# Two-layer state-space vision block on eight cores: the middle stage's rounds reordered, first scan loads moved ahead, and x and the output kept channels first

**Trace summary.** The page is one execution under the profiler, slowest core; times in us unless marked ns, Lnnn a source line. Parts: engine busy times, 40 slices in busy tenths (PEclk is TensorE's granted clock), DMA queues, the critical chain, the costliest instruction groups (busy, mean ns, idle before and its releaser), DMA issues. The chain is left out here.

```text
span 2312.6 us, 29978 instructions; the slowest of 8 cores (2270.2 to 2312.6 us)
## 1 busy us (share of the span) xinstructions
PE 1818.1 (79%) x10116; PEld 785.7 (34%) x10116; DVE 1665.7 (72%) x1339; ACT 1219.2 (53%) x2051; POOL 1473.5 (64%) x754
## 2 busy tenths in 40 slices
PE   6997899999998856777667776647788888687777
PEld 3544677644443322222212111102222222233425
DVE  2675555511144546888989999889999998987994
ACT  3654344323555737766756666545555544443542
POOL 1555677600000227977978988778988887976983
PEclk9998899999999878878887877767988998876978
DMA  3223323200111156666565565676566567657563
GB/s 103 58 60 91 89 79 78 58 27 14 41 34 41 56 122 167 166 163 178 162 167 154 152 177 151 176 154 147 131 159 154 131 166 176 152 137 169 140 154 88
DMA packets 147939, 278.76 MB, mean 121 GB/s; under 512 B 30246, under 2 KB 79506, under 8 KB 147788
## 3 DMA queue, kind: packets, MB, share of 16 engines
q1 hardware_dynamic: 147788, 276.83, 47.0%
HBM read 205.18 MB, written 71.57 MB: 120 GB/s over the span
## 5 line engine op out<-in xcount | busy, mean ns | idle before, releaser
L1922 POOL TENSOR_TENSOR SC<-SC,BRS 128x1024 f32<-128x1024 f32 x384 | 901.1, 2358 | 239.5 <-PE PY L713 123.3
L1771 DVE TENSOR_TENSOR_SCAN SC<-SC,CR,PU 128x1024 f32<-128x1024 f32 x245 | 575.0, 2347 | 67.7 <-ACT SC L1132 37.3
L713 PE MATMUL PU<-PTS,SELB 128*128 128x512 bf16 x658 | 239.0, 451 | 336.9 <-DVE SC L1771 312.4
L1132 ACT ACTIVATE SC<-SC,A 128x1024 f32<-128x1024 f32 x329 | 375.2, 1142 | 139.5 <-DMA SC<-dld 139.4
L1548 DVE TENSOR_TENSOR PU<-PU,BRS 128x1024 f32<-128x1024 f32 x329 | 398.0, 1210 | 50.8 <-PE PU L713 50.5
L713 PE MATMUL PY<-SC,CB 128*32 128x256 f32 x3072 | 285.5, 454 | 2.4 <-ACT YS L1132 2.4
L713 PEld LDWEIGHTS PU<-PTS,SELB 128*128 128x128 bf16 x658 | 53.4, 104 | 533.4 <-issue 525.8
L1771 DVE TENSOR_TENSOR_SCAN SC<-SC,PU 128x1024 f32<-128x1024 f32 x84 | 192.1, 2287 | 39.9 <-ACT SC L1132 30.7
L1891 POOL TENSOR_TENSOR RB<-RB,BRS 96x504 f32<-96x504 f32 x8 | 10.0, 1250 | 284.5 <-ACT BRS L1132 284.5
L713 PE MATMUL PB<-RA,PX 96*128 96x512 f32 x288 | 169.8, 680 | 0.6 <-ACT SC L1132 0.6
L1551 DVE SCALAR_TENSOR_TENSOR T<-RA,V,T 128x512 f32<-128x512 f32 x96 | 106.4, 1108 | 62.9 <-POOL T L1825 60.4
(11 more groups left out here) (297 smaller groups left out, 3221.7 us busy)
## 6 DMA issues: line engine op xcount, KB each, us to landing
SC<-dld SPq DMA_DIRECT2D x192, 512.0 KB, 5.7
BRS<-bcd SPq DMA_DIRECT2D x64, 512.0 KB, 9.2
PTS<-ptd SPq DMA_DIRECT2D x288, 64.0 KB, 4.2
ptd<-RA SPq DMA_DIRECT2D x22, 576.0 KB, 4.3
yd<-YS SPq DMA_DIRECT2D x96, 128.0 KB, 3.7
tkd<-RB SPq DMA_DIRECT2D x32, 230.0 KB, 3.9
RA<-tkd SPq DMA_DIRECT2D x32, 230.0 KB, 2.6
RA<-tkd SPq DMA_DIRECT2D x64, 115.0 KB, 2.6
```

Source lines behind the costliest of these rows:

```text
L713: return nc.tensor.matmul(out, w, x, start=start, stop=stop, skip_group_check=True)
L1132: return ac.activation(out, in_, f, **kw)
L1771: v.tensor_tensor_scan(h, a, x, 0.0 if first else K.CR[:, gi:gi + 1], MUL, ADD).then_inc(S["s_scan"], 1)
L1922: po.tensor_tensor(K.HC[:, w % NHC, :], K.H[:, w % NH, :], K.BR[:, (w // 24) % NBR, 1, w % 2, :], MUL).then_inc(S["s_mulC"], 1)
```

**Starting point.**

- three runs, us: 2351.48, 2303.34, 2406.11 (median 2351.48)
- the profiled execution, us: 2314.44; span of its slowest core 2312.6
- span of the cores, us: 2270.2 to 2312.6, granted clock 0.861 to 0.883
- busy: PE, DVE, ACT, POOL, us: 1818.1, 1665.7, 1219.2, 1473.5
- DMA: 278.76 MB, mean 121 GB/s

**Computes.**

```python
# layer 0, x: (8, 64, 64, 192) f32
xl, z = split(einsum('bhwc,dc->bhwd', x, W_in))             # 384 each
xc = silu(depthwise3x3(xl) + conv_b)
xs = stack([xc in row order, xc in column order])
y = scan over 4096 positions, 2 directions, 32 states, heads of 64
out = x + einsum('bhwd,cd->bhwc', y * silu(z), W_out)
out = out + W2(silu(W1(out) + b1)) + b2                     # 192 -> 768 -> 192
# layer 1, on halves of 96 channels
xl, xr = out[..., :96], out[..., 96:]
xl_out = relu(conv1x1(relu(bn(conv3x3(relu(bn(conv3x3(bn(xl)))))))))
xi, z = split(einsum(ln(xr), in_proj_w))                    # 192 each
xi = silu(depthwise3x3(xi) + conv2d_b)
dt, B, C = x_proj(xs4)                                      # 4 directions, 16 states
delta = softplus(dt_proj(dt) + bias)
h = exp(delta * A) * h + (delta * u) * B;  y = sum_n h * C  # scan over 4096
xr_out = out_proj(ln(y of the 4 directions + D * u) * silu(z))
result = interleave(xl_out, xr_out) + out                   # channels 2c and 2c+1
```

**Modification.** The reordering, in the list of steps:

```diff
-EARLY, LATE_TAPS = 4, 5
+EARLY, LATE_TAPS = 6, 5
+PAIR = [0] + [p for q in range(1, 8) for p in (2 * q, 2 * q - 1)] + [15]
     def gate_and_mlp(self):
         yield from self.step("c.begin")
-        yield from self.woven(8, "c.load", "c.gate", "c.outp", "c.mlp", "c.mlp2", "e.ln", "e.inproj", None, "e.conv")
+        yield from self.step("c.load", 0)
+        self.steps.append(("e.begin", 0, 0))
+        for r in range(-1, 11):
+            for name, strip_, *which in (
+                    ("c.outp", r, 0, 1), ("c.gate", r + 1, 0, 1, 2, 3), ("e.conv", r - 3, 0, 1), ("c.mlp2", r - 1, 0, 1, 2),
+                    ("e.conv", r - 3, 2, 3), ("c.mlp2", r - 1, 3), ("e.conv", r - 3, 4, 5, 6), ("c.mlp2", r - 1, 4), ("c.mlp", r, 0, 1),
+                    ("e.ln", r - 1, 0, 1), ("c.mlp", r, 2), ("e.conv", r - 3, 7), ("e.ln", r - 1, 2, 3), ("c.load", r + 2, 0),
+                    ("c.mlp", r, 3), ("e.ln", r - 1, 4), ("c.mlp", r, 4), ("e.conv", r - 3, 8), ("c.mlp", r, 5),
+                    ("e.inproj", r - 1, 0, 1, 2, 3)):
...
-    first += listed(Order.layer0) + mlp[:mlp_end] + [("f.begin", 0, 0)]
...
+    first += listed(Order.layer0) + mlp[:ready] + merged(mlp[ready:ends], listed(Order.drive, 0)) + [("s.first", 0, 0)]
+    first += mlp[ends:] + [("f.begin", 0, 0)]
+
+    spans = {"f.project": (0, 1.5), "f.steps": (1.5, 4), "f.soft": (4, 7), "f.drive": (7, 9), "f.rest": (9, 16)}
+    streams = [([step for step in listed(Order.drive, s) if step[0] == name], 10.5 * (s - 1) + a, 10.5 * (s - 1) + b)
+               for s in range(1, 16) for name, (a, b) in spans.items()]
...
+        shared = itertools.cycle((2, NP))
...
+                elif step[0][0] in "abce" and n < begun:
+                    bank = turn = (turn + 1) % NPRE
+                elif step[0] == "e.ln" and n < last_c:
+                    bank = NP + 1
                 elif step[0][0] in "abce":
-                    bank = turn = (turn + 1) % NPRE
+                    bank = turn = next(shared)
                 else:
-                    bank = min(range(NP), key=free_from.__getitem__)
+                    bank = min(range(2 if n < last_c else NP), key=free_from.__getitem__)
```

The first loads, on SyncE's queue, issued ahead of the last convolution strips; the partner tiles get a second buffer and are fetched one group earlier:

```diff
+    def s_first(_, p):
+        sp.wait_ge(*X.at("e_p", 32))
+        sp.wait_ge(*X.at("zo0", 64))
+        fetch_bc(0)
+        sp.wait_ge(*X.at("zo1", 64))
+        fetch_pt(0)
+        sp.wait_ge(*X.at("half", 13, "e"))
+        fetch_de(0)
+        fetch_pt(1)
+        for j in range(1, ND):
+            fetch_de(j)
...
         if u == 0 and p == 0:
             X.take_over(sp, "e")
-            fetch_bc(0)
-            for n in range(NPT):
-                fetch_pt(n)
-            for n in range(ND):
-                fetch_de(n)
-            fetch_partner(0)
+            for n in range(2):
+                fetch_partner(n)
```

Channels first, for x and the output (the host transposes); the left half adds its residual in stage d and is stored at once, and the right half alone is left for stage h:

```diff
-        dma(K.XI[:, i % 2, :, :], xv[i], f"xin{i % 2}")
+        dma(K.XT[:, i % 2, :, :], A["x"][:, :, strip(i)].rearrange("k p n -> p k n"), f"xin{i % 2}")
-            for q in range(4):
-                t = pe.transpose(pb[0:96, q * 128:(q + 1) * 128], K.XI[:, i % 2, q, hh * 96:(hh + 1) * 96], K.IDENT)
-            act(K.XT[:, i % 2, hh, :], X.bank(("a.turn", i, 0), hh)[0:96, :], ACT.Copy).then_inc(S["a_xT"], 1)
-            dma(K.xTd[:, :, strip(i)].rearrange("k p n -> p k n"), K.XT[:, i % 2, :, :], f"xt{i % 2}")
...
+            po.tensor_tensor(t, t, K.X2[:, i % 2, :], ADD).then_inc(S["d_res"], 1)
-            dma(K.xld[:, strip(i)], K.T1[0:96, i % 2, :], f"xlo{i % 2}")
+            dma(A["out"][0, :, strip(i)], K.T1[0:96, i % 2, :], f"xlo{i % 2}")
...
-        mm(o[:, 0::2], K.LEFT[i % 2][:, s_], K.IDENT[0:96, 0:96], p % 2 == 0, False)
-        mm(o[:, 0:96], K.RES[i % 2][0][:, s_], K.IDENT[0:96, 0:96], False, False)
-        mm(o[:, 96:192], K.RES[i % 2][1][:, s_], K.IDENT[0:96, 0:96], False, False)
-        for j in range(2):
-            mm(o[:, 1::2], K.GATE[i % 2][:, strip(j)][:, s_], K.WPB[:, j * 96:j * 96 + 96], False, False)
+        mm(pb, K.IDENT[0:96, 0:96], K.RES[i % 2], True, False)
+        for j in range(2):
+            mm(pb, K.WPB[:, j * 96:j * 96 + 96], K.GATE[i % 2][:, strip(j)], False, False)
```

More of the change, by code:

```diff
@@ L91 @@
 NDL = 5
+PAIR = [0] + [p for q in range(1, 8) for p in (2 * q, 2 * q - 1)] + [15]
+TURN_OF = [PAIR.index(p) for p in range(16)]
 NTK, AHEAD = 10, 4
@@ L114, in parts @@
         "e.begin": [TURN] * 2, "e.ln": [TURN] * 5, "e.inproj": [TURN] * 4, "e.conv": [TURN] * 9,
-        "f.begin": [TURN], "f.project": [TURN] * 2 if i % 2 == 0 else [],
+        "f.begin": [TURN], "f.project": [TURN] * 2 if PAIR[i % 16] % 2 == 0 else [],
+        "f.put": [TURN] * 2, "s.first": [TURN],
         "f.steps": [TURN] * 4, "f.soft": [TURN] * 4, "f.drive": [TURN] * 2, "f.rest": [TURN] * 6,
         "g.mean": [TURN] * 4, "g.var": [TURN] * 3,
-        "h.gates": [TURN] * 3, "h.base": [TURN] * 4, "h.final": [TURN] * 5,
+        "h.gates": [TURN] * 3, "h.base": [TURN], "h.final": [TURN] * 2,
     }[name]
+STAGES = ("f.project", "f.steps", "f.soft", "f.drive", "f.rest", "f.put")
 class Order:
@@ L169, in projection @@
         yield from self.step("a.begin")
-        yield from self.woven(8, "a.load", "a.turn", "a.project")
+        yield from self.woven(8, "a.load", "a.project")
     def convolution(self):
@@ L176, in gate_and_mlp, with drive @@
         yield from self.step("c.begin")
-        yield from self.woven(8, "c.load", "c.gate", "c.outp", "c.mlp", "c.mlp2", "e.ln", "e.inproj", None, "e.conv")
-    def steps_and_drive(self):
-        yield from self.woven(16, None, "f.project", "f.steps", "f.soft", "f.drive", "f.rest")
+        yield from self.step("c.load", 0)
[7 more added lines that the diff above has]
+                    ("e.inproj", r - 1, 0, 1, 2, 3)):
+                if 0 <= strip_ < 8:
+                    for p in which:
+                        self.steps.append((name, strip_, p))
+                        yield TURN
+            if r == 0:
+                self.steps.append(("e.begin", 0, 1))
+    def drive(self, s):
+        for name in STAGES:
+            yield from self.step(name, s)
     def left_half(self):
@@ L208, in merged @@
         return [(x, y)[w][n] for _, w, n in sorted(at)]
[L210 to L217, removed]
+    mlp = listed(Order.gate_and_mlp)
+    ready, ends = mlp.index(("c.outp", 7, 1)) + 1, mlp.index(("e.inproj", 7, 3)) + 1
     rows, conv = listed(Order.projection), listed(Order.convolution)
@@ L223, in order @@
     first = rows[:ahead] + [step for _, step in sorted(at)]
-    first += listed(Order.layer0) + mlp[:mlp_end] + [("f.begin", 0, 0)]
[L225 to L231, removed]
+    first += listed(Order.layer0) + mlp[:ready] + merged(mlp[ready:ends], listed(Order.drive, 0)) + [("s.first", 0, 0)]
[3 more added lines that the diff above has]
+               for s in range(1, 16) for name, (a, b) in spans.items()]
+    streams += [([("f.put", s, p)], 10.5 * (s - 1) + 13 + 3.5 * p, 10.5 * s) for s in range(1, 16) for p in range(2)]
+    streams.append((listed(Order.left_half), 176, 310))
     at = [((u + p / 3, 0, 0), ("s", u, p)) for u in range(NU + LAG + 1) for p in range(3)]
     for w, (steps, begin, end) in enumerate(streams):
-        at += [((begin + (end - begin) * n / len(steps), 1 + w, n), step) for n, step in enumerate(steps)]
+        at += [((begin + (end - begin) * n / len(steps), min(1 + w, 4), n), step) for n, step in enumerate(steps)]
     for i in range(8):
@@ L290, in emptied @@
         return [("taps", 2 * i + p // 4 + 1)]
-    if name == "f.project" and i % 2 == 0 and p < 2:
-        return [("f_xd", i + p + 1)]
+    if name == "f.project" and p < 2:
+        return [("f_xd", PAIR[i] + p + 1)]
     if name == "f.steps" and p < 4:
@@ L298, in emptied @@
         return [("act_copy", 2 * BY_POOL[m + 2] + p + 1)]
-    if name == "h.base" and p in (0, 2):
-        return [("h_copy", 2 * i + p // 2 + 1)]
+    if name == "h.base":
+        return [("h_copy", i + 1)]
     return []
@@ L356 @@
         "ys0": {"s": 768}, "ys1": {"s": 768},
-        "gy": {"s": 96}, "pa": {"s": 16 * 72},
+        "gy": {"s": 96}, "pa0": {"s": 16 * 36}, "pa1": {"s": 16 * 36},
         "tok0": {"h": 64}, "tok1": {"h": 64},
-        **{f"hx{j}": {"h": 192} for j in range(2)}, "ho0": {"h": 64}, "ho1": {"h": 64}}
+        **{f"hx{j}": {"h": 64} for j in range(2)}, "ho0": {"h": 64}, "ho1": {"h": 64}}
 SETUP = {"xin0": 16, "xin1": 16, "weights": 16, "b_act": 2, "b_dve": 14}
@@ L387, in take_banks @@
         free_from = [0] * NP
+        begun = place[("f.project", 0, 0)]
+        last_c = max(n for n, step in enumerate(steps) if step[0][0] == "c")
+        shared = itertools.cycle((2, NP))
         for n, step in enumerate(steps):
@@ L395, in take_banks @@
                     bank = NPRE
-                elif tail and step[0][0] == "e":
+                elif step[0][0] == "e" and (tail and n < begun or n > last_c):
                     bank = turn = NP + (turn - NP + 1) % 2
```

(127 more changed lines are left out.)

150 lines of the change are left out of this document (66 added, 84 removed), and 4 rows, old and new, of the table SHARED.

**Predicted.** VectorE was taken to bound layer 1's scan, so the gain had to come from starting it sooner. Terms 22 + 8 + 17 + 8 + 5 - 10 + 5 + 4 = 59 us, 50 kept from 2314: 2264 us, range 2215 to 2320.

**After the run.** The changed kernel takes 2207.01 us (median of four runs, 2201.48 to 2210.04). The kernel before, with one more run beside them, takes 2328.52 us (2303.34 to 2406.11). The profiled execution took 2208.73 us with a span of 2207.0 us on its slowest core.

What follows compares the result with a forecast made beforehand.

Steps and rivals of the forecast that it cites:

- What bounds: Layer 1's scan, from about 850 us on: bound by VectorE, whose two main operations stay, so gain needs an earlier start.
- First loads, 22 us: Ahead of layer 1's scan: issuing its first loads under the last convolutions takes about 22 us off.
- Two convolution strips off TensorE, 17 us: Ahead of layer 1's scan: 20 matmuls of two records each leave TensorE, 17 us; VectorE and GpSimd have room.
- Closer rounds, 5 us, less 10 us for the narrow banks: Middle stage: closer rounds shorten the drain, perhaps 5 us; only two banks serve it, which may give 10 us back.
- 8 us for step tile 1: The second step tile's matmuls move into the scan, saving some 8 us and putting nothing on VectorE.
- A second buffer for the partner tile hardly matters, since TensorE is not the scan's bound: In the scan: a second partner buffer hardly matters, as TensorE is not its bound; no gain was counted.
- First stage, 5 us for the transposes: First stage: TensorE isn't the limit everywhere; 64 transposes and their 16 evictions gone give 5 us.
- First units of the scan, 8 us: From 875 to 900 us VectorE does 12 of 25 us; loads in hand early should save some 8 us.
- Tail, 4 us: At the end: the same matmul columns remain, with fewer loads, giving 4 us.
- The way to a slower kernel: Middle: narrow banks and VectorE taps idle TensorE a quarter of 325 us, costing 81 us: 2340 us; over 2% slower, chance 0.06.
- Rounding: Whole kernel: the terms summed to 59 us, of which 50 were kept.

**Why the prediction got the direction right and the size too small.**

The main cause of the outcome is that the middle stage, from the end of layer 0's scan to the start of layer 1's, got 56.6 us shorter (425.6 to 369.0 us on the slowest cores; 57.3 us between the medians of the eight cores, whose stretches sum to the 97 us that the kernel gained). Three parts of the change carry it: each, undone alone, makes the stage longer again. The changed kernel with one part undone at a time, and what its middle stage then took over the 369.0 us; the last column is what the median over the eight cores grew by:

| undone | middle stage, us | more | whole kernel, us (changed: 2207.0) | middle stage, more by medians |
|---|---|---|---|---|
| closer rounds and the step tile within them | 391.3 | 22.3 | 2229.9 | 25.0 |
| convolution strips off TensorE (6 back to 4) | 387.6 | 18.6 | 2226.6 | 20.8 |
| first loads under the last convolutions | 385.6 | 16.6 | 2223.1 | 19.3 |

The eight cores of the changed kernel take 364.0 to 369.0 us for this stage, and those of the three others 383.9 to 393.8, so each part, in its one trace, stands clear of the scatter between cores. The parts sum to 57.5 us on the slowest cores, close to the 56.6 us gained, but to 65.1 us for 57.3 between the medians. So they overlap by some 8 us, or something else in the change costs as much; the close sum is partly luck.

Point by point:

- **The forecast was faster, 2264 us; measured 2207.0 us, 8 us below the low end of the range (2215).** Forecast were 50 us less, measured 97. The forecast counted from the profiled 2314 us, and 0.9577 of that is 2216 us, at the low edge of the range.
- **What bounds.** I said that VectorE bounds layer 1's scan, that the change leaves its work alone, and that the gain comes from an earlier start. That held: VectorE's busy time is 1668.9 us after 1665.7, and the scan starts 74.3 us sooner (795.0 for 869.3 us), three quarters of the gain.
- **First loads, 22 us.** Measured 16.6 us of the stage (19.3 between the medians), 16 us of the kernel. The whole gap was counted as removable; 7.7 of the 23.8 us of the wait for the first input tile stay. I had this term a little too large.
- **Two convolution strips off TensorE, 17 us.** Measured 18.6 us of the stage, of which 16.3 us are TensorE's busy time. I took 60 records (entries of the trace) in 25 us from a stretch in which TensorE never paused, and two records for each f32 matmul; 40 records are then 16.7 us. A record shows 592 ns and more in the profile, which would be 23.7 us for 40; a good part is overlap, so the count in a full stretch is the better price. (The Trainium skill, "FP8 and Floating Point Precision", TensorE Precision Notes, has true FP32 as 4 passes through the array. If a pass takes a cycle for each of 512 columns at 2.4 GHz, I estimate 0.85 us from it; two records here take 0.83 us.)
- **Closer rounds, 5 us, less 10 us for the narrow banks; 8 us for step tile 1.** The step on the rounds failed by its size, and with the 10 us for the two PSUM banks left to the end of the stage it had the wrong sign: forecast was a net loss of 5 us. Undoing the rounds, the narrow banks and the earlier merging of step tile 0 (the first of the tiles that hold the scan's step sizes) cost 22.3 us of the stage: TensorE's idle time went from 22.8 to 37.9 us, its busy time from 346.2 to 353.4 us at a granted clock of 0.92 instead of 0.95. I saw the 20 us of idle time before 825 us and took the end of the stage as a drain worth little. It is a chain of short waits on single strips (9.5 us for ScalarE, 7.4 us for GpSimd, 6.2 us for VectorE), and another strip or a step tile beside them fills it. The two banks weren't tried alone, nor the step tile without the rounds; any cost of the banks is inside the net 22.3 us. The 8 us for moving step tile 1's matmuls into the scan aren't shown by a run. TensorE's busy time in the stage fell by 31.5 us; the strips account for 16.3 and the rounds for 7.2, which leaves 8.0 us of work for it. Whether the stage is shorter by them stays open, since the three parts above account for its length without it.
- **A second buffer for the partner tile hardly matters, since TensorE is not the scan's bound.** A partner tile is what is added to a group's scan result; for the first direction it is a tile of the convolution output. This step was wrong in its reason and in its size. With these tiles loaded as late as before, and all else as in the changed kernel, it took 2225.7 us, 18.7 us more; by the medians of the eight cores the scan's first 24 units take 3.3 us more and units 24 to 162 10.9 us more. It isn't TensorE that matters here. ScalarE scales each partner tile before TensorE adds it, and it makes the decays in the same queue. It waited 60.3 us for 12 of these tiles in the kernel before, 3.2 us in the changed one and 52.2 us with the late loads; the decay behind a waiting scale came late, and VectorE with it. With the late loads VectorE waited 44.4 us for decays, against 23.0. Between the two kernels themselves this gain can't be seen: units 24 to 162 take 531.5 us before and 539.9 us after (medians 530.0 and 534.3), as VectorE's products wait 27.4 us for TensorE in them where they waited 4.0. (The Trainium skill, "Perfetto Trace Analysis", Tensor Engine Instruction, says that ScalarE, VectorE and GpSimd are strictly first in, first out. The trace before agrees: of the 68.0 us that VectorE's scans wait for decays, 34.9 us come with a wait for a partner tile among the six ScalarE instructions ahead of the decay.)
- **First stage, 5 us for the transposes.** Measured 17.7 us between the traces, and the kernel before with x channels first alone takes 2286.7 us, 14 to 29 us less. I priced it by TensorE's share. The first tap on VectorE runs 7.9 us sooner (38.8 us for 46.7), as load, transpose, eviction and projection stood in a row. The last tap runs 19.3 us sooner (181.6 for 200.9), so 11.4 us more come in between: VectorE's waits for GpSimd's partial sums fell from 60.4 to 39.7 us between the two traces (41.0 with x channels first alone), and ScalarE has 16 evictions less in its order. That the chain between these three engines sets the stage's rate is argued from those waits and not shown by a run of its own.
- **First units of the scan, 8 us.** Measured 15.4 us for the first 24 (97.2 to 81.8), 12.2 between the medians. The late partner loads give 4.1 of them back, and two step tiles packed into the first 16 units 8.6. A step tile that holds all 192 channels of one direction feeds 24 units by itself, where before two were needed; I had read that in the diff only as work moved.
- **Tail, 4 us.** Measured 3.5 us.
- **The way to a slower kernel**, narrow banks and more taps on VectorE making TensorE idle a quarter of the middle, didn't come: TensorE was idle for 22.8 of 369.0 us. VectorE has 141.0 us of work in those 369.0.
- **Rounding.** I summed 59 us and kept 50, with no row for the deduction.

What stays open: the scan from its 25th unit on. Between the medians of the eight cores, units 24 to 162 are 4.3 us longer after the change and the units behind them 9.0 us shorter. In the first of these stretches VectorE's products wait 20 to 29 us for TensorE on every core of every kernel with the new scan, also with the late partner loads and with two step tiles packed as before, and 2 to 6 us on every core of the kernel before and of that with x channels first alone. What the kernels with the new scan share, and the others lack, is above all the layout of the step tiles, one direction with all 192 channels, and the even spacing of most of them. No run parts these two from each other or from the rest of the new scan, so what makes TensorE late, and what it would be worth to mend it, isn't known.

**What to carry to other kernels.**

Price a load that an idle engine waits for by what stands behind it in that engine's order: some 50 us of waits on an engine with half its time free cost 14 to 19 us of the kernel, since the critical engine's input came next in the queue. Then look whether the time comes back elsewhere: here VectorE's waits for another engine, TensorE, grew in the same units. At the seam of two stages read the single waits of the engine that was saturated before it; short waits on the last strips are the sign that work of the next stage can be woven in, here 22 us, and loads of the next stage belong ahead of the last work of the old one, here 17 us. For f32 matmuls take the price from the count of records in a stretch without a pause, not from the mean duration of a record.

**What the runs showed of the hardware that I had not expected.**

- A record of an f32 matmul of 512 columns reads 592 ns, while 60 of them stand in 25 us, 417 ns apart, at a granted clock of 1.00. The Trainium skill, "Perfetto Trace Analysis", Tensor Engine Instruction, says that the end of a TensorE instruction is estimated; the rows agree.
- The granted clock of the middle stage isn't told by TensorE's idle time alone: it was 0.95 with 22.8 us idle, 0.92 with 37.9 us idle in short waits, and 0.93 with 42.2 us idle of which 27.1 us were one wait. With the short waits TensorE's busy time was 7.2 us longer, which is part of the 22.3 us; with the one long wait it was not longer (343.4 us for 346.2).
- The eight cores of one trace, each doing the same work, take from 1275.0 to 1304.7 us for the last 360 units of the scan. A difference of some 15 us between the slowest cores of two traces isn't evidence for a change within the scan; the medians of the eight cores, 2 us apart for two kernels with the same scan, tell more.
